# Output projection of a gated convolution layer as three products of rounded and remaining parts

**Profile.** How to read it: one execution, slowest core, us unless ns; L and a number is a source line. 1 busy time by engine, 2 the same in 40 slices (tenths; PEclk the granted TensorE clock), 3 DMA queues, 4 the chain that set the end, 5 groups by cost and what they waited for, 6 DMA issues and landing times.

```text
span 560.2 us, 11494 instructions
## 1 busy us (share of the span) xinstructions
PE 515.7 (92%) x4082; PEld 455.7 (81%) x4082; DVE 378.6 (68%) x807; ACT 300.4 (54%) x578; POOL 249.8 (45%) x247
## 2 busy tenths in 40 slices
PE   7999999999999996879999999999999999999910
PEld 6788899988999885568888998889988899889810
DVE  4988546338777896856866668666686667863265
ACT  3555555546667754524665655656556565563342
POOL 1244000002222222655086666866668666646564
PEclk9999999999999999979999999999999999999975
DMA  9416887522543447226375556755577556633689
GB/s 245 131 38 154 206 248 241 177 78 77 156 124 116 129 139 230 87 66 198 112 179 120 109 168 178 178 115 112 167 178 178 111 115 168 178 37 40 127 229 318
DMA packets 64646, 83.38 MB, mean 149 GB/s; under 512 B 9824, under 2 KB 51680, under 8 KB 63584
## 3 DMA queue, kind: packets, MB, share of 16 engines
q1 hardware_dynamic: 51648, 65.30, 37.7%
q0 software_dynamic: 12288, 16.79, 17.0%
q10 hardware_dynamic: 672, 0.79, 0.5%
HBM read 60.44 MB, written 21.36 MB: 146 GB/s over the span
## 4 chain that ended last, share of the span: by engine, by line
PE 82%; DVE 8%; DMA 3%; ACT 2%; issue 2%; POOL 2%; POOLq 0%; DVEq 0%; SPq 0%; ACTq 0%
PE ps L629 52%; PE ps L741 10%; PE ps L776 9%; PE ps L874 2%; PE ps L765 2%; PE ps L795 2%; DMA stage<-ffn_sum 2%; DVE bn L1267 1%; PE ps L803 1%; PE ps L787 1%; DMA x_region<-in_L_attn_x 1%; DVE idx L1444 1%; PE ps L639 1%; DVE zw L1442 1%; DVE zw L1447 1%
## 5 line engine op out<-in xcount | busy, mean ns | idle before, releaser
L582 POOL DMA_INDIRECT ffn_sum<-yrow,sidx x48 | 77.9, 1624 | 46.9 <-ACT yrow L1180 39.6
L629 PE MATMUL ps<-rT_hi,w_hi 128*128 128x512 f32 (+1 forms) x248 | 95.8, 386 | 1.0 <-DVE hid L1592 0.9
L629 PE MATMUL ps<-rT_lo,w_hi 128*128 128x512 f32 (+1 forms) x248 | 95.2, 384 | 0.0
L629 PE MATMUL ps<-rT_hi,w_lo 128*128 128x512 f32 (+1 forms) x248 | 95.1, 384 | 0.0
L1592 DVE TENSOR_TENSOR hid<-ps,silu 128x512 f32<-128x512 f32 x60 | 41.5, 691 | 74.3 <-PE ps L629 62.8
L629 PE MATMUL ps<-w_hi,hid_hi 128*128 128x256 f32 x256 | 73.7, 288 | 1.4 <-DVE hid_lo L1637 1.4
L629 PE MATMUL ps<-w_lo,hid_hi 128*128 128x256 f32 x256 | 72.5, 283 | 0.0
L629 PE MATMUL ps<-w_hi,hid_lo 128*128 128x256 f32 x256 | 72.5, 283 | 0.0
L574 POOL DMA_INDIRECT stage<-ffn_tokens,gidx x48 | 53.8, 1120 | 21.1 <-issue 11.0
L776 PE MATMUL ps<-woutT,zw 128*128 128x256 f32 x256 | 60.2, 380 | 0.3 <-DVE zw L1400 0.3
L1166 ACT ACTIVATE silu<-ps 128x512 f32<-128x512 f32 x60 | 35.8, 597 | 45.0 <-PE ps L629 45.0
(11 more groups left out here) (180 smaller groups left out, 1064.8 us busy)
## 6 DMA issues: line engine op xcount, KB each, us to landing
stage<-in_L_ffn_w SPq DMA_DIRECT2D x48, 512.0 KB, 5.1
x_region<-hankel_rows SPq DMA_DIRECT2D x16, 512.0 KB, 4.3
x_region<-in_L_attn_x SPq DMA_DIRECT2D x8, 512.0 KB, 4.4
x_region<-hankel_rows SPq DMA_DIRECT2D x32, 128.0 KB, 4.7
zw<-in_L_attn_x SPq DMA_DIRECT2D x16, 256.0 KB, 3.0
ffn_sum<-zeros SPq DMA_DIRECT2D x16, 256.0 KB, 2.8
ffn_tokens<-zw SPq DMA_DIRECT2D x16, 256.0 KB, 2.2
stage<-ffn_sum SPq DMA_DIRECT2D x8, 512.0 KB, 6.2
```

The lines of the kernel that those rows point to most:

```text
L582: pool.indirect_dma_start(out=acc_dram, out_offset=bass.IndirectOffsetOnAxis(ap=numbers[:, k:k + 1], axis=0), in_=yrow[s][:, k, :], in_off ...
L629: op = pe.matmul(o, a, m, start=n == 0, stop=n == len(todo) - 1)
```

**Timings so far.**

| what | value |
|---|---|
| time, median of 3 runs | 561.28 us (560.89 to 562.65) |
| the profiled execution's own time | 562.05 us |
| its span | 560.2 us |
| granted TensorE clock, share of full speed | 0.976 |
| busy in the span: TensorE, VectorE, ScalarE, POOL | 515.7, 378.6, 300.4, 249.8 us |
| one steady step of the gate stage (144.38 to 150.58 us in the chain of waits) | 6.20 us |
| line 776 (the output projection) in the chain that ended last | 8.7% of the span |

**Computes.**

```python
def attn(x, w_in, b_in, w_a, b_a, w_b, b_b, w_out, b_out):      # x: (8, 512, 256) f32
    z = jnp.einsum('bth,eh->bet', x, w_in) + b_in[None, :, None]
    za, zb = z[:, :256, :], z[:, 256:, :]
    ca = causal_depthwise_conv64(za, w_a, b_a)
    cb = causal_depthwise_conv64(zb, w_b, b_b)
    cat = jnp.concatenate([ca * sigmoid(cb), cb * sigmoid(ca)], axis=1)      # the gated values
    return jnp.einsum('bet,he->bth', cat, w_out) + b_out                      # the output projection

def reference(...):
    x = x + layernorm(attn(layernorm(x), ...))
    x = x + layernorm(ffn(layernorm(x), ...))      # router, top 64 tokens for each of 16 experts, SwiGLU, scatter-add
    return x
```

**Patch.**

`woutT` and the gated values are each written as a rounded part (f32r) and the rest. ScalarE rounds `woutT` once during the convolution stage and VectorE forms its rest. In the gate stage, for each unit, ScalarE rounds the gated values in two instructions of 128x512, between the second norm and the next unit's sigmoids; POOL subtracts in two instructions of 128x512, between its two rstd computations. TensorE's projection becomes three f32r products, 24 matmuls per unit in place of 16 records (8 matmuls) of f32. It waits for the rests; VectorE's gated tiles, written again two units later, wait for POOL's subtraction and no longer for the projection.

```diff
@@ -100,6 +100,7 @@
     ctx = ExitStack()
     front = ExitStack()
     first = ExitStack()
+    gates_only = ExitStack()

     def sb(name, shape, dt=F32, at=None):
         return (at or ctx).enter_context(nc.sbuf_tensor(name, shape, dt))
@@ -206,6 +207,11 @@
     win_lo = sb("win_lo", [P, DB, C2], F32R, first)
     bin_sb = sb("bin_sb", [P, C2], F32, first)
     first.close()
+    wout_hi = sb("wout_hi", [P, CB, D], F32R, gates_only)
+    wout_lo = sb("wout_lo", [P, CB, D], F32R, gates_only)
+    gated_hi = [sb(f"gated_hi{s}", [P, CB, STOK], F32R, gates_only) for s in range(2)]
+    gated_lo = [sb(f"gated_lo{s}", [P, CB, STOK], F32R, gates_only) for s in range(2)]
+    gates_only.close()
     front.close()


@@ -261,7 +267,8 @@

     wout_sum_ready = sem("wout_sum_ready"); wout_centred = sem("wout_centred"); rw2_cleared = sem("rw2_cleared")
     gT_ready = sem("gT_ready"); sig_ready = sem("sig_ready")
-    gate_ready = sem("gate_ready")
+    gate_ready = sem("gate_ready"); gated_hi_ready = sem("gated_hi_ready"); gated_lo_ready = sem("gated_lo_ready")
+    wout_hi_ready = sem("wout_hi_ready"); wout_lo_ready = sem("wout_lo_ready")
     o_ready = sem("o_ready"); y_out = sem("y_out"); y_squared = sem("y_squared"); y_vare = sem("y_vare"); y_rstd = sem("y_rstd")
     xres_loaded = [sem(f"xres_loaded{s}") for s in range(2)]
     x1_ready = sem("x1_ready"); x1_bn = sem("x1_bn"); x1_stats = sem("x1_stats"); x1_rstd = sem("x1_rstd"); x1_nmr = sem("x1_nmr"); h_ready = sem("h_ready")
@@ -515,6 +522,11 @@
         pad_before(B - 2)
         pad_before(B - 1)

+        def split_gated(u, s, k):
+            pool.wait_ge(gated_hi_ready, 2 * u + k + 1)
+            pool.tensor_tensor(gated_lo[s][:, k:CB:DB, :], gated[s][:, k:CB:DB, :], gated_hi[s][:, k:CB:DB, :].bitcast(F32),
+                               ALU.subtract).then_inc(gated_lo_ready, 1)
+
         def scalars_y(u, s):
             pool.wait_ge(y_squared, u + 1)
             pool.tensor_scalar(vare[0][s][:, 0:ST], ssq[s][:, :], 1.0 / D, EPS, ALU.mult, ALU.add).then_inc(y_vare, 1)
@@ -526,6 +538,10 @@
                 if n >= 4:
                     _hold(pool, x1_ready, n - 3, pool_passed)
                 scalars_y(n - 2, n % 2)
+            if _on(n, 0):
+                split_gated(n, n % 2, 0)
+                split_gated(n, n % 2, 1)
+            if _on(n, 2):
                 if n >= 4:
                     _hold(pool, h_ready, n - 3, pool_passed)
                 scalars(1, n % 2, ST, n - 2, x1_stats, x1_rstd)
@@ -767,14 +783,14 @@

         def project_out(u, s, i):
             if i == 0:
-                pe.wait_ge(gate_ready, 4 * u + 4)
+                pe.wait_ge(gated_lo_ready, 2 * u + 2)
                 if u >= 1:
                     pe.wait_ge(y_out, u)
                 else:
                     pe.wait_ge(conv_out_v, NCH - 1)
-            for c in range(CB):
-                op = pe.matmul(ps[:, 4, i * D:(i + 1) * D], gated[s][:, c, i * P:(i + 1) * P], woutT[:, c, :],
-                               start=c == 0, stop=c == CB - 1)
+            at = slice(i * P, (i + 1) * P)
+            op = three(ps[:, 4, i * D:(i + 1) * D], [(gated_hi[s][:, c, at], gated_lo[s][:, c, at], wout_hi[:, c, :], wout_lo[:, c, :])
+                                                     for c in range(CB)])
             if i == ST - 1:
                 op.then_inc(o_ready, 1)

@@ -825,7 +841,7 @@
                 route2(n - 4)
         pe.wait_ge(small_in, 16 * 6)
         pe.wait_ge(rw2_cleared, 1)
-        pe.wait_ge(wout_centred, CB)
+        pe.wait_ge(wout_lo_ready, 1)
         _pipeline(gate_step)

         def busy_after(signal, count, n):
@@ -1042,6 +1058,9 @@
             conv_out(q, q % HRING)
             if q + SHIFT_AHEAD < NCH:
                 shift_down(q + SHIFT_AHEAD)
+            if q == NCH // 2 + 2:
+                act.wait_ge(wout_centred, CB)
+                act.activation(wout_hi[:, :, :], woutT[:, :, :], ACT.Copy).then_inc(wout_hi_ready, 1)


         def branch(s, k, a):
@@ -1056,6 +1075,12 @@
                 for a in range(2):
                     act.activation(sig[s][2 * k + a].rearrange("p (j t) -> p j t", t=BLK), branch(s, k, a), ACT.Sigmoid,
                                    bias=beff[:, k, a:a + 1]).then_inc(sig_ready, 1)
+
+        def round_gated(u, s, k):
+            act.wait_ge(gate_ready, 4 * u + 2 * k + 2)
+            if u >= 2:
+                act.wait_ge(o_ready, u - 1)
+            act.activation(gated_hi[s][:, k:CB:DB, :], gated[s][:, k:CB:DB, :], ACT.Copy).then_inc(gated_hi_ready, 1)

         def square_y(u, s):
             act.wait_ge(y_out, u + 1)
@@ -1099,6 +1124,9 @@
                 square_y(n - 2, n % 2)
             if _on(n, 3):
                 norm_h(n - 3, (n - 3) % 2)
+            if _on(n, 0):
+                round_gated(n, n % 2, 0)
+                round_gated(n, n % 2, 1)
             if _on(n, -1):
                 sigmoids(n + 1, (n + 1) % 2)
             if _on(n, 4):
@@ -1379,6 +1407,9 @@
                 shift_up(q + SHIFT_AHEAD)
             if q == NCH // 2:
                 centre_wout()
+            if q == NCH // 2 + 4:
+                dve.wait_ge(wout_hi_ready, 1)
+                dve.tensor_tensor(wout_lo[:, :, :], woutT[:, :, :], wout_hi[:, :, :].bitcast(F32), ALU.subtract).then_inc(wout_lo_ready, 1)


         def branch(s, k, a):
@@ -1387,8 +1418,8 @@
         def gates(u, s, k):
             dve.wait_ge(sig_ready, 4 * u + 2 * k + 2)
             for a in range(2):
-                if k == 0 and a == 0 and later(u, 2):
-                    dve.wait_ge(o_ready, u - 1)
+                if a == 0 and later(u, 2):
+                    dve.wait_ge(gated_lo_ready, 2 * u - 3 + k)
                 dve.scalar_tensor_tensor(gated[s][:, 2 * a + k, :].rearrange("p (j t) -> p j t", t=BLK), branch(s, k, a),
                                          beff[:, k, a:a + 1], sig[s][2 * k + 1 - a].rearrange("p (j t) -> p j t", t=BLK),
                                          ALU.add, ALU.mult).then_inc(gate_ready, 1)

```

**Forecast.** In the gate stage a loop through ScalarE and VectorE was to take over from TensorE: about 11 steady steps at 0.25 us give 2.8 us, the last projection 0.6; 561.3 - 3.4 is about 557.9 us, range 553.5 to 561.8.

**Outcome.** Slower: a run takes 1.7% more time than it did.

The changed kernel takes 572.12 us (569.70 to 573.36, 4 runs) against 561.96 us before (median with the runs beside it): the ratio is 1.0171, 95% interval 1.0141 to 1.0201, so it is slower by 1.7%, some 10 us. The profiled execution took 571.04 us, with a span of 569.2 us and a mean granted clock of 0.972.

The account below looks back on a forecast made before the run.

Parts of the forecast that it names:

- TensorE's step gets 0.65 us shorter: Gate stage: 24 split products take 2.8 us per unit against 3.46 us, so TensorE's step falls to 5.6 us.
- A loop through ScalarE and VectorE takes over, at about 6.0 us a step: Gate stage: ScalarE's rounding delays the router's sigmoid 1.2 us, so only some 0.25 us of the 0.65 is kept.
- POOL has room for it: Gate stage: two half-size subtractions add 2.4 us a step on POOL, and rests are ready before the projection wants them.
- Nothing lost in the four steps with the search: Last four gate-stage steps: VectorE's search fills the step, so no change was counted.
- Nothing lost at the start of the stage: First units of the gate stage: the forecast's sum had no term for any loss there.
- The last unit's projection gives 0.6 us: Drain of the gate stage: the last projection stands alone, so its shortening was counted as 0.6 us gained.
- The way to the other side: POOL's splits delay the second norm's rstd or slow VectorE: 6.35 us a step, 563.5 us; slower was given 0.16.
- The rival that the rest comes too late for TensorE: Written for a follow-up: TensorE waits on POOL's rests; without that wait, 559 to 561 us; no chance given.

**Why the prediction was wrong.**

It forecast 557.9 us, faster, and the kernel takes 572.12 us, slower. **The main cause is that POOL's subtractions hold VectorE's instructions, and VectorE is on the loop that sets the step.** A 128x2 addition of eps (the small constant added to the second norm's variance) on VectorE took 1013 ns in the mean, 169 ns before; beside a subtraction it ended when that did (in one steady step at 167.36 us against 167.34); the residual addition of the first unit took 2.92 us in place of 0.88. Where POOL was kept as busy with clearing a tile, and the addition of eps was taken off VectorE, so that nothing was held, the kernel took 561.64 us, a ratio to the kernel before of 0.9999 [0.9962, 1.0035] in place of 1.0171 [1.0141, 1.0201]: 10.5 us less than the changed kernel. Beyond the first unit, POOL's time itself was not the matter.

The steps of the forecast, one by one:

- **TensorE's step gets 0.65 us shorter: right but for 0.05 us.** Half a projection went from 1.73 to 1.43 us at full clock, 0.60 us a step. With one f32 product put back, the kernel took 573.83 us, so the split products themselves cost nothing, but most of their gain was lost in waits.
- **A loop through ScalarE and VectorE takes over, at about 6.0 us a step: right in size, in part in its path.** With POOL's subtractions left out and the rounding kept, the step was 5.95 us and the kernel took 558.92 us, 1.0 us from the forecast. Before the change the step was 6.2 us. But TensorE had not left the loop: in that kernel the chain of waits goes from one bias addition through ScalarE's work to the router product, then through TensorE's step to a bias addition two steps later, 11.91 us on (159.61 to 171.52 us).
- **"POOL has room for it": the step that failed.** I counted POOL's instructions as time on POOL alone, 2.4 us a step against an idle engine, and looked only at when its results were wanted. POOL did have the time. But its subtractions ran for 2.8 us of every steady step, and VectorE's addition of eps, started 1.2 us before their end, was done only when they were; the router product and the bias addition, both on the loop, stand behind it on VectorE. Leaving the subtractions out took 13 us off the changed kernel.
- **Nothing lost in the four steps with the search: wrong for the same reason.** There VectorE itself has no slack, so the whole hold counts: 28.62 / 4 = 7.16 us a step against 6.24 before and 6.07 without subtractions. The steady steps, which had 0.25 us to win, stood at 6.27 us.
- **Nothing lost at the start of the stage: wrong by 2.7 us in the first unit and 2.9 in the next two.** The first unit has no earlier step to hide rounding and subtraction behind: TensorE's first product started at 124.83 us, after 1.27 us of idling for POOL, and ran at a granted clock of 0.50 for 3.4 us. The held residual addition then kept back the bias addition of unit 1, and TensorE, after 2.83 us of waiting for it, had the lower clock once more from 138.4 to 141.8 us. The forecast had no term for it.
- **The last unit's projection gives 0.6 us: not so.** It did become shorter, 3.69 us before and 3.10 us after, but the last bias addition came 4.89 us after the one before it in both kernels: VectorE reached it 0.38 us after the projection's end before the change, 0.96 us after it now.
- **The way to the other side was named, but too small.** I gave POOL slowing VectorE a step of 6.35 us and 563.5 us in all. The steady step came to 6.27 us, near it; the search steps and the first three units, 9.3 us together, were not in that sum.

The rival that the rest comes too late for TensorE fell: with TensorE not waiting for it the kernel still took 571.04 us. Moving the addition of eps to POOL alone gave 568.92 us: the steady steps fell to 6.07 us, but the hold now fell on the residual addition (736 ns in the mean), and the search steps hardly fell. With POOL clearing a tile in place of subtracting, and eps left on VectorE, the kernel took 564.24 us: eps was still held (923 ns), but in the steady steps the router product behind it started 0.04 us after ScalarE's sigmoid, where beside the subtraction it had started 0.58 us after it; the steady steps took 6.03 us and the search steps 6.61 us. Why the next instruction is kept back beside the one and not beside the other is not shown. Only with both edits did the search steps come down to 6.05 us.

The Trainium skill, "SBUF — State Buffer", section "Who interferes with whom", states that GpSimd shares its ports with the second pair of VectorE, that a `tensor_scalar` in a two-port mode contends with any GpSimd instruction and a VectorE instruction with two SBUF inputs only with one that reads, and that the one that comes second is blocked until the first ends. The traces agree: the addition of eps was held by subtractions (1013 ns) and by clearing (923 ns), the two-input residual addition by subtractions (2.92 us in the first unit) and not by clearing (480 ns). In which mode the addition of eps ran, no row shows.

**What to carry to other kernels.**

Before work is put on an idle POOL, go through VectorE's instructions that will fall beside it in the timeline, and ask which of them take one source or two from SBUF and what waits for them; an instruction of 0.17 us took 1.2 here. Where VectorE sets the pace, as in the steps with the search here, the hold beside a subtraction was paid in full (7.16 us a step against 6.07). And a pipeline's first pass pays for the new stages without anything to hide them, and, as TensorE did here, for a lower clock after the engine stood idle.

**What the runs showed of the hardware that I had not expected.**

- A small instruction was held like a large one: two elements per partition waited until POOL's instruction ended, up to 1.2 us, and 256 per partition up to 1.5 us.
- It goes by kind: bn_stats kept its 418 ns beside the subtractions, and so did the instructions with an operand in PSUM (the four additions and products that form the gated tiles of unit 1 ran partly beside a subtraction in the usual 1.66 us).
- What stands behind a held instruction fared differently: beside a clearing, VectorE's router product was begun 0.5 us before the held addition of eps ended, and ended with it; beside a subtraction it was begun only 0.09 us before that end.
- POOL pays as well: two subtractions of 128x512 took 2.52 us beside an idle VectorE (unit 1, from 125.28 us) and 2.79 us in the steady steps, where the residual addition runs into their start.
